# A pairwise-interaction tower on one core: block 0's schedule, the middle products' tiling, and the last block's tail

## What was changed

- Block 0: the look-ups for block 1 sit in rounds 3 to 17 (before: 8 to 28), four of each group's eight one-hot chunks are made by VectorE (before: two), and the turns of the cold groups stand at rounds 0, 6, 11, 17, 23, 32, 41 (before: 2, 8, 12, 17, 23, 33, 42). Ahead of block 0 the table splits and comparisons are interleaved otherwise.
- The cold fields' first rows travel in the same DMA as block 0's ids (before: a second DMA, waited for too); GpSimd still gathers 112 times per block. A fourth looked-up group is provided for in the code, with `WIDE_BLOCKS = ()`: it is used in no block. Group 3's window is doubled.
- The middle products (512 -> 256) are four matmuls of 32 output columns each, in four column tiles, in place of one of 128.
- In the last block VectorE makes the MLP's input in one operation, with a quarter of the samples in each quarter of the partitions; the first MLP layer runs as four row tiles of 128 samples; ScalarE and VectorE share its relu; the middle products run one output half after the other.

```diff
+
+DOUBLE = HOT_GROUPS + 1
+
+
+def chunks(k):
+    return WIDE_CHUNKS if k == WIDE_GROUP else CHUNKS
+
+
+def act_chunks(b, k):
+
+    if b == 1:
+        return 4
+    return 8 if k == WIDE_GROUP else 6
 
 
...
-BITES_FIRST = {**spread_out(0, 8, (6, 3, 3, 3, 3, 6)), **spread_out(1, 17, (15, 9)), **spread_out(2, 23, (9, 3, 3, 3, 3, 3))}
+def at_rounds(ahead, k, places, first=0):
+    return [(i, (ahead, k, first + n)) for n, i in enumerate(places)]
+
+
+BITES_FIRST = {**spread_out(0, 3, (3, 3, 3, 3, 6, 6)), **spread_out(1, 9, (3, 3, 3, 6, 9)),
+               **spread_out(2, 14, (3, 6, 6, 9)), **spread_out(WIDE_GROUP, 18, (3, 6, 3, 6, 6, 6))}
...
-AHEAD = {47: (2, 0, 0), 49: (2, 0, 1), 51: (2, 0, 2)}
-SQUARES_FIRST = {**{at: (1, 0, c) for c, at in enumerate((0, 2, 4, 6, 8, 10))},
-                 **{at: (1, 1, c) for c, at in enumerate((11, 12, 13, 14, 15, 16))},
-                 **{at: (1, 2, c) for c, at in enumerate((17, 19, 20, 21, 23, 24))}, **AHEAD}
-SQUARES_LATER = {**{at: (1, 0, c) for c, at in zip((3, 4, 5), (6, 8, 10))},
-                 **{at: (1, 1, c) for c, at in enumerate((12, 14, 16, 23, 25, 27))},
-                 **{at: (1, 2, c) for c, at in enumerate((35, 37, 39, 41, 43, 45))}, **AHEAD}
-EQUALS_FIRST = {4: (1, 0, 6), 6: (1, 0, 7), 14: (1, 1, 6), 16: (1, 1, 7), 21: (1, 2, 6), 22: (1, 2, 7)}
-EQUALS_LATER = {6: (1, 0, 6), 8: (1, 0, 7), 18: (1, 1, 6), 20: (1, 1, 7), 42: (1, 2, 6), 44: (1, 2, 7)}
-TURNS_FIRST = {FIRST_ROUND[g] - 1: g for g in range(HOT_GROUPS, GROUPS)}
+SQUARES_AHEAD = at_rounds(2, 0, (47, 49, 51))
+SQUARES_FIRST = (at_rounds(1, 0, (0, 1, 2, 3)) + at_rounds(1, 1, (4, 6, 8, 9)) + at_rounds(1, 2, (10, 11, 13, 14)) +
+                 at_rounds(1, WIDE_GROUP, (15, 16, 17, 18)) + SQUARES_AHEAD)
+SQUARES_LATER = (at_rounds(1, 0, (6, 8, 10), 3) + at_rounds(1, 1, (12, 14, 16, 23, 25, 27)) +
+                 at_rounds(1, 2, (35, 37, 39, 41, 43, 45)) + SQUARES_AHEAD)
+EQUALS_FIRST = (at_rounds(1, 0, (1, 2, 3, 5), 4) + at_rounds(1, 1, (8, 9, 10, 11), 4) +
+                at_rounds(1, 2, (13, 13, 14, 15), 4) + at_rounds(1, WIDE_GROUP, (16, 17, 18, 18, 20, 21), 4))
+EQUALS_LATER = at_rounds(1, 0, (8, 10), 6) + at_rounds(1, 1, (18, 20), 6) + at_rounds(1, 2, (42, 44), 6)
+TURNS_FIRST = {0: 3, 6: 4, 11: 5, 17: 6, 23: 7, 32: 8, 41: 9}
 TURNS_LATER = {FIRST_ROUND[g] - 3: g for g in range(HOT_GROUPS, GROUPS)}
 MLP_AFTER = {2: "center", 3: "variance", 6: "normalize", 18: "up_0", 19: "up_1", 20: "up_2", 21: "up_3",
...
+        windows = sb("windows", [P, GROUPS + DOUBLE, BS])
...
         def place(b, g):
-            return g + HOT_GROUPS * (b % 2) if g < HOT_GROUPS else g + HOT_GROUPS
+            return g + DOUBLE * (b % 2) if g < DOUBLE else g + DOUBLE
...
+            sp.dma_start(selector[:, :, :], select).then_inc(select_in, 16)
+            sp.dma_start(vectors_sb[:, :], vectors).then_inc(vectors_in, 16)
...
-            sp.dma_start(w1_sb[:, :], w1).then_inc(mlp_weights_in, 16)
+            for q in range(QUADS):
+                sp.dma_start(w1_sb[C * q:C * (q + 1), :], w1).then_inc(mlp_weights_in, 16)
             sp.dma_start(w2_sb[:, :, :], w2.rearrange("(m p) n -> p m n", p=P)).then_inc(mlp_weights_in, 16)
+            sp.dma_start(last_context_sb[:, :], last_context).then_inc(last_context_in, 16)
...
         @block.gpsimd
         def _(pool):
-            pool.wait_ge(bases_in, 16)
             pool.wait_ge(first_cold_ids_in, 16)
-            pool.tensor_tensor(rows_sb[:, 0, :, :], ids_sb[:, 0, :, :],
-                               bases_sb[:, :, :], ALU.add
-                               ).then_inc(first_rows, 1)
-            pool.wait_ge(first_rows, 1)
-            for b in range(BLOCKS):
-                if b == 1:
-                    pool.wait_ge(later_rows, 1)
-                for g in range(COLD_GROUPS):
-                    if b:
-                        pool.wait_ge(cold_windows, COLD_GROUPS * (b - 1) + g + 1)
-                    for t in range(TURNS):
-                        pool.indirect_dma_start(
-                            x_rows[:, g, t, :], None, cold_rows[:, :],
-                            bass.IndirectOffsetOnAxis(ap=rows_sb[:, b, g, t:t + 1], axis=0)
-                        ).then_inc(gathered[g], 16)
+            pool.tensor_tensor(rows_sb[:, 0, :, :], rows_sb[:, 0, :, :], first_rows, ALU.add).then_inc(first_rows_ready, 1)
+            pool.wait_ge(first_rows_ready, 1)
+            for b, g in GATHERS:
+                if b and g == GATHERED_GROUPS[1][0]:
+                    pool.wait_ge(later_rows_ready, 1)
+                if (b, g) in SAME_BEFORE:
+                    pool.wait_ge(cold_windows, GATHER_NO[SAME_BEFORE[b, g]] + 1)
+                for t in range(TURNS):
+                    pool.indirect_dma_start(
+                        x_rows[:, g - HOT_GROUPS, t, :], None, cold_rows[:, :],
+                        bass.IndirectOffsetOnAxis(ap=rows_sb[:, b, g - HOT_GROUPS, t:t + 1], axis=0)
+                    ).then_inc(gathered[g - HOT_GROUPS], 16)
 
         @block.scalar
         def _(act):
             def split_high(k):
                 act.wait_ge(hot_tables_in[k], 16 * GROUP)
-                act.activation(hot_part(k, 0), hot_stage(k).rearrange("p (c e) -> p c e", e=E), ACT.Copy
...
-            act.dma_start(ids_sb[:, 0, :, :], ids[:, 0, :, :]).then_inc(first_cold_ids_in, 16)
-            act.dma_start(bases_sb[:, :, :], bases).then_inc(bases_in, 16)
-            act.dma_start(first_ids[:, :], hot_ids[:, 0:BS]).then_inc(first_ids_in, 16)
-            act.dma_start(selector[:, :, :], select).then_inc(select_in, 16)
+            def last_mlp():
+
+                b = BLOCKS - 1
+                square_centered(b)
+                take_root(b)
+                act.wait_ge(last_ups, 1)
+                for c in range(M1):
+                    act.activation(a1[:, c, 0:2 * LN].rearrange("p (q b) -> p q b", q=2),
+                                   t_ps[:, 0, :, c * LN:(c + 1) * LN], ACT.Relu, bias=const("b1", c)).then_inc(a1_ready, 1)
+                for m in range(M2):
+                    middle_relu(b, m, t_ps[:, 2, m, :])
+                store_out(b)
+
+            act.dma_start(ids_sb[:, 0:2, :, :], ids[:, 0:2, :, :]).then_inc(first_cold_ids_in, 16)
+            act.dma_start(first_ids[:, :], hot_ids[0:len(HOT), 0:BS]).then_inc(first_ids_in, 16)
             act.dma_start(hot_ids_sb[:, :], hot_ids.rearrange("f (c n) -> (f c) n", n=HOT_IDS_N)
                           ).then_inc(all_hot_ids_in, 16)
             act.dma_start(matrices_sb[:, :], matrices).then_inc(matrices_in, 16)
-            act.dma_start(ids_sb[:, 1:, :, :], ids[:, 1:, :, :]).then_inc(later_cold_ids_in, 16)
...
             prepare_first_ids()
+            convert(0)
             split_high(0)
             split_middle(0)
-            convert(0)
+            split_high(1)
+            convert(1)
+            split_middle(1)
             store_hot_ids()
-            split_high(1)
-            split_middle(1)
-            convert(1)
             split_high(2)
+            split_middle(2)
             evacuate_hot(0, 0)
-            split_middle(2)
...
+            def compare_first(k, first, end):
+                for c in range(first, end):
+                    compare_ids(k, c)
+
+            dve.wait_ge(vectors_in, 16)
+            compare_first(0, 0, 2)
             split_rest(0)
+            compare_first(0, 2, 4)
             split_low(0)
-            dve.wait_ge(vectors_in, 16)
-            for k in range(HOT_GROUPS):
-                if k + 1 < HOT_GROUPS:
-                    split_rest(k + 1)
-                for c in range(CHUNKS):
-                    compare_ids(k, c)
-                if k + 1 < HOT_GROUPS:
-                    split_low(k + 1)
+            compare_first(0, 4, 6)
+            split_rest(1)
+            compare_first(0, 6, CHUNKS)
+            split_low(1)
+            compare_first(1, 0, 4)
+            split_rest(2)
+            compare_first(1, 4, CHUNKS)
+            split_low(2)
+            compare_first(2, 0, CHUNKS)
             for b in range(BLOCKS):
                 for i in range(NR):
...
-                        compare_ids(*equals(b)[i])
+                    for q, c in equals(b).get(i, ()):
+                        compare_ids(q, c)
             norm(BLOCKS - 1)
+            dve.wait_ge(normed, BLOCKS)
+            dve.wait_ge(last_context_in, 16)
+            dve.scalar_tensor_tensor(last_z[:, :], normed_sb[:, :], const("gamma"), last_context_sb[:, :], ALU.mult, ALU.add
+                                     ).then_inc(last_z_ready, 1)
+            dve.wait_ge(last_ups, 1)
+            for c in range(M1):
+                dve.tensor_scalar(a1[:, c, 2 * LN:4 * LN].rearrange("p (q b) -> p q b", q=2),
+                                  t_ps[:, 1, :, c * LN:(c + 1) * LN], const("b1", c), 0.0, ALU.add, ALU.max
+                                  ).then_inc(last_a1_ready, 1)
 
         @block.tensor
...
+            def middle(b, m, c, into):
```

(117 more changed lines are left out.)

236 lines of the change are left out of this document (123 added, 113 removed).

## What the kernel has to compute

```python
e = stack([tbl_f[ids[:, f]] for f in range(40)], axis=1)   # 2048 x 40 x 32, f32
for each of the 780 pairs i < j:
    p[:, pair] = sum((e[:, i] @ W[pair]) * e[:, j])          # W[pair] is 32 x 32
h = p @ dense_w + dense_b                                   # 780 -> 16
z = (h - mean(h)) * rsqrt(var(h) + 1e-3) * gamma + beta     # over the 16
x = concat([z, dense_ctx], axis=1)                          # 32 wide
x = relu(x @ W_top1 + b_top1)                               # 32 -> 512
x = relu(x @ W_top2 + b_top2)                               # 512 -> 256
y = x @ W_top3                                              # 256 -> 1
```

## Where the time went without the edit

| | |
|---|---|
| time, median of 3 runs | 649.04 us (648.26 to 654.22) |
| the profiled execution: its own time, its span | 653.95 us, 652.2 us |
| TensorE matmul busy | 614.2 us (94%) |
| VectorE busy | 544.3 us (83%) |
| GpSimd busy | 430.5 us (66%) |
| ScalarE busy | 259.5 us (40%) |
| shares of the chain that ended last | PE 58%, POOL 29%, issue 9% |

### Profiler output for the unedited kernel

The page is one execution under the profiler, slowest core; times in us unless marked ns, Lnnn a source line. Parts: engine busy times, 40 slices in busy tenths (PEclk is TensorE's granted clock), DMA queues, the critical chain, the costliest instruction groups (busy, mean ns, idle before and its releaser), DMA issues.

```text
span 652.2 us, 10996 instructions
## 1 busy us (share of the span) xinstructions
PE 614.2 (94%) x4676; PEld 176.0 (27%) x4676; DVE 544.3 (83%) x512; ACT 259.5 (40%) x189; POOL 430.5 (66%) x453
## 2 busy tenths in 40 slices
PE   2899889989999997999999999999999999999968
PEld 0422222222222221222322222222222232222222
DVE  2979778889999995589989999789989997799930
ACT  4477399560004933416762954525701001000022
POOL 5777777777777777777777777777777777710000
PEclk9979999999999998999999999999999999999978
DMA  5295001210000002020110002000000000000000
GB/s 147 75 256 155 15 15 46 46 14 15 13 14 14 15 14 48 15 45 15 21 38 15 14 15 48 14 14 14 15 14 14 14 14 15 14 4 1 1 1 0
DMA packets 23697, 20.85 MB, mean 32 GB/s; under 512 B 8264, under 2 KB 22756, under 8 KB 23648
## 3 DMA queue, kind: packets, MB, share of 16 engines
q0 software_dynamic: 14336, 7.37, 7.6%
q1 hardware_dynamic: 8312, 12.17, 6.8%
q10 hardware_dynamic: 1000, 0.60, 0.4%
HBM read 20.05 MB, written 0.06 MB: 31 GB/s over the span
## 4 chain that ended last, share of the span: by engine, by line
PE 58%; POOL 29%; issue 9%; DMA 1%; DVE 1%; ACT 1%; ACTq 0%; DVEq 0%; POOLq 0%
POOL x_rows L380 28%; PE t_ps L654 25%; PE h_ps L667 20%; PE misc_ps L638 4%; PE misc_ps L704 4%; PE t_ps L704 1%; PE t_ps L693 1%; DVE products L551 1%; PE misc_ps L712 1%; PE misc_ps L693 1%; DMA x_rows<-in_cold_rows,rows_sb 1%; DMA bases_sb<-in_bases 1%; ACT z_cat L451 0%; DVE sq_sb L562 0%; PE misc_ps L683 0%
## 5 line engine op out<-in xcount | busy, mean ns | idle before, releaser
L551 DVE TENSOR_TENSOR products<-t_ps,windows 128x1024 f32<-128x1024 f32 (+1 forms) x424 | 488.9, 1206 | 62.2 <-PE t_ps L654 59.5
L380 POOL DMA_INDIRECT x_rows<-in_cold_rows,rows_sb x448 | 429.9, 960 | 136.5 <-issue 135.9
L654 PE MATMUL t_ps<-windows,w_sb 32*128 32x512 f32 x1680 | 294.9, 648 | 13.0 <-DVE products L551 6.1
L667 PE MATMUL h_ps<-products,dw_sb 128*16 128x512 f32 x1680 | 226.1, 606 | 0.0
L654 PEld LDWEIGHTS t_ps<-windows,w_sb 32*128 32x128 f32 x1680 | 96.8, 186 | 166.9 <-issue 93.1
L418 ACT ACTIVATE one_hot<-hot_ids_h,vectors_sb 125x2048 bf16<-125x2048 f16 x54 | 107.4, 1989 | 12.4 <-PE misc_ps L638 12.3
L423 ACT ACTIVATE one_hot<-one_hot 125x2048 bf16<-125x2048 bf16 x54 | 103.1, 1910 | 1.6
L638 PE MATMUL misc_ps<-one_hot,hot_parts 125*32 125x512 bf16 x1152 | 80.4, 386 | 5.4 <-ACT one_hot L423 2.6
L667 PEld LDWEIGHTS h_ps<-products,dw_sb 128*16 128x16 f32 x1680 | 27.9, 95 | 163.9 <-issue 104.8
L638 PEld LDWEIGHTS misc_ps<-one_hot,hot_parts 125*32 125x32 bf16 x1152 | 33.3, 98 | 70.1 <-issue 49.0
L436 ACT ACTIVATE h_sb<-h_ps,vectors_sb 128x512 f32<-128x512 f32 x4 | 2.7, 687 | 110.2 <-PE h_ps L667 110.2
(11 more groups left out here) (34 smaller groups left out, 76.8 us busy)
## 6 DMA issues: line engine op xcount, KB each, us to landing
x_rows<-in_cold_rows,rows_sb POOLq DMA_INDIRECT x448, 2.4
hot_ids_h<-hot_ids_dram SPq DMA_DIRECT2D x9, 512.0 KB, 5.0
products<-in_tbl SPq DMA_DIRECT2D x12, 125.0 KB
w_sb<-in_w_rows SPq DMA_DIRECT2D x1, 960.0 KB, 15.4
dw_sb<-in_dw SPq DMA_DIRECT2D x4, 228.0 KB, 11.1
w_sb<-in_w_rows SPq DMA_DIRECT2D x1, 896.0 KB, 12.2
w_sb<-in_w_rows SPq DMA_DIRECT2D x1, 704.0 KB, 9.2
dw_sb<-in_dw SPq DMA_DIRECT2D x4, 168.0 KB, 8.7
```

Of the source, the lines that this page charges most:

```text
L380: pool.indirect_dma_start(x_rows[:, g, t, :], None, cold_rows[:, :], bass.IndirectOffsetOnAxis(ap=rows_sb[:, b, g, t:t + 1], axis=0)).then ...
L551: dve.tensor_tensor(products[:, m % RING, at, :], t_ps[:, m % SLOTS, at, :], factor, ALU.mult).then_inc(multiplied, 1)
L654: last = pe.matmul(t_ps[:, m % SLOTS, s % 2, :], w_sb[s * E:(s + 1) * E, i * P:(i + 1) * P], window(b, ROUNDS[i][s][0])[s * E:(s + 1) * E, ...
L667: last = pe.matmul(h_ps[QUAD * s:QUAD * s + D, :], dw_sb[:, UNITS_BEFORE[i] + at, :], products[:, m % RING, s % 2, :], start=(i == 0), sto ...
```

## Expected

GpSimd's gathers were taken to bound the kernel up to round 21 of block 1, then TensorE, then the serial tail. Gather start 0.5, middles 4.8 and tail 5 made 10.3 us off 649.04: 639.0 us, between 634 and 645.

## Measured

The edit saved 2.8% of the run time.

The changed kernel takes 632.74 us (median of 4 runs, 632.13 to 633.59) against 650.88 us for the kernel before (4 runs, 648.26 to 654.22): a ratio of 0.972, 95% interval 0.9666 to 0.9773, and 18.1 us less. (The 649.04 us ahead of the prediction is the median of three of these four runs of the kernel before.) The prediction was 639.0, range 634 to 645.

What follows compares the result with a forecast made beforehand.

Steps and rivals of the forecast that it cites:

- Gathers set the time up to group 7 of block 1, so a faster block 0 gains nothing.: Up to round 21 of block 1: GpSimd's unbroken gathers limit; a faster block 0 only lengthens VectorE's waits, counted as nothing.
- 0.5 us for gathers that start without the second DMA.: Start of GpSimd's gathers: not needing the second DMA was counted as a gain of 0.5 us.
- A landing taken as given: Block 1, group 7's turn: it waits 6.33 us for the gather landing at 255.39 us, taken as GpSimd's limit.
- The rounds behind the wait: After group 7's gather in block 1: TensorE limits in nearly unbroken rounds; only the middles there were given a gain.
- Middles: 24 times 0.2 us.: Blocks 0 to 2's middles, behind the wait or nearly so: column tiles save 0.2 us each, 4.8 us in all.
- The way to a slower kernel that the prediction named: Column-tiled middles that don't overlap take 2 us or more instead of 1.06, adding over 20, about 665 us; slower: 0.05.
- Tail: 5 us.: Last block's serial tail: one VectorE input operation, shorter ups and relus, and an overlapped last product gain 5 us together.
- the last product: End of the tail: the first half of the last product slips under the second relu, gaining 0.8 us.
- I expect more of them to run at 1.2 GHz, for which I take back 2 us: Tail's middles: they start 6 us earlier, but more run at the lower TensorE clock, costing 2 us of that gain.

## Afterwards

### Why the prediction was wrong in size and right in direction

The prediction of 639.0 us took 10.3 us off; the medians gave 18.1 and the traces 21.2. The largest part of the outcome is the last block's tail: putting its old MLP input and first layer (the "ups") back cost 8.0 us, 640.69 against 632.74 us, and 7.4 of it lie in the tail by the trace. Next come the middle products in column tiles (6.0 us more with each as one matmul of 128 columns, 4.4 of it in the blocks by the trace, the rest in the tail, where the clock was low for longer) and the earlier start of GpSimd's gathers (3.8 us when undone, 2.3 by the trace). The parts were undone one at a time and needn't add up.

Two terms were too small, and one was missing. Of the 10.9 us by which the traces passed the sum, 4.6 lie up to the turn (VectorE's transpose) of block 1's group 7, which was to come 0.5 us sooner and came 5.1 sooner; 2.8 lie in the rounds behind it, which had no term; and 3.7 lie in the tail, which was to gain 5 us and gained 8.7. The middles in the blocks gave 0.2 less than their term.

- *Gathers set the time up to group 7 of block 1, so a faster block 0 gains nothing.* The limit was the right one: in both kernels that turn waits for its gather (6.33 us before, 0.56 after, with 2.6 and 3.8 us at the two turns ahead of it). Block 0 finished its rounds 12 us sooner and waited most of that away. With block 0's old places alone put back the kernel took 634.91 us, 2.2 more, so "nothing" may be too little, but no run shows what would earn it. In the one trace of that VectorE reached the turn at 252.40 us and waited for no gather; 2.9 us of this are a slow look-up (matmuls of one-hot rows with a table) ahead of block 0, and look-ups slow by 1.4 to 1.7 us are in three traces with the new places too. Without it VectorE would arrive at about 249.5 (an estimate), ahead of the gather that the changed kernel waited for until 250.28.
- *"0.5 us for gathers that start without the second DMA."* This is the first step that failed. The first gather moved from 6.63 to 3.90 us, 2.73 and not 0.5. The trace of before had the price: GpSimd idled 5.48 us until the first rows, a 56 KB DMA issued at 1.16 us and landed at 5.86, while SyncE was issuing eight table loads of 125 KB; the ids in the other DMA were there at 3.94. In the changed kernel one DMA issued at 0.74 us lands after 2.4 us. With the old order of the first DMAs alone put back (ids and first rows in two, the table loads ahead) the first gather went to 6.27 us, the turn of group 7 from 250.3 to 252.5, and the kernel to 636.52 us.
- *A landing taken as given.* The prediction took the turn's 255.39 us as gather pace, though the chain of waits gave 4.94 us from issue to landing, where 2.4 is the median. A 512 KB load had begun 0.7 us ahead of that gather's issue. In the changed kernel SyncE issues it at 211 us, and the gather lands in 2.4 us; with only that reordered in the kernel before, it landed in 2.3 us. In the traces this is 2.5 of the 5.1 us by which the turn moved; in the timed runs of that one edit it can't be told from zero (ratio 0.9993, 0.9965 to 1.0021). The Trainium skill, in "DMA: Bandwidth & Descriptors", section "Issuing engines are not separate DMA queues", says that DMAs of different engines end up on the same 16 DMA engines and interleave; these two landings agree.
- *The rounds behind the wait* were left out of the sum. Before, TensorE idled 4.7 us, and the 6 us behind the turn of group 7 had a mean granted clock of 0.59. In the changed kernel the waits lie earlier and are shorter. The clock drops behind two of them too (0.66 at 210 to 220 us and again at 230 to 240), but VectorE still came to group 7's turn 0.56 us ahead of its gather, so faster rounds would only have waited longer there; the rounds behind the turn run at 1.00. From that turn to group 8's the trace of after is 4.23 us shorter, 1.4 of it by the middles; the other 2.8 us are a late start of TensorE and the low clock together. No run isolates it.
- *Middles: 24 times 0.2 us.* Right: 1.06 us became 0.86, and blocks 2 and 3 are 1.60 and 1.57 us shorter. With one matmul for each middle the blocks took 4.4 us more. The page "TensorEngine Tiling (Array Packing)" of the Trainium skill, section "Key Properties", says that a change of tiling mode drains TensorE while a change of tile doesn't. This case agrees: a middle behind a contraction, column-tiled as it is, costs 0.2 us less than one of the other shape. The way to a slower kernel that the prediction named, 2 us or more for a middle in tiles that don't overlap, didn't come; by its own terms it would give 669 us or more, and not 665.
- *Tail: 5 us.* The middles did start earlier, by 6.6 us where 6 was forecast, and the last product gave 0.9. The step that failed is "I expect more of them to run at 1.2 GHz, for which I take back 2 us". All 7.19 us of the old ups, and not most of them, had run at that level, and behind the new ones it went the other way: 1.9 us of the middles ran at that level (619.0 to 620.9) where 4.1 had (638.1 to 642.2), and 2.2 us less at half the clock are the 1.1 us that they gained. The idle time ahead of the ups was shorter, 2.2 us where it was 3.8, and this bears on it: with VectorE's input made 1.6 us later the tail grew by 3.9. How long the clock stays down isn't fixed by it, though, as said below, so a part of the 1.1 us may be luck.

### What to carry to other kernels

When an engine works at a fixed pace and others wait for it, its very first instruction is on the path: read what it waits for in the first microseconds, and what the DMA queues are given ahead of that. Read the landing time of the transfer that ends a wait against the median of its kind; if it is twice that, look for the large transfer issued just ahead of it. And when one limit is moved, price the next one: how early the waiting engine was is all that the move can bring.

### What the runs showed of the hardware

- TensorE's clock stayed at 1.2 GHz in the tail for longer behind longer idle times, but the idle time didn't fix it. Behind 2.2 us it was down for 3.4 us in the changed kernel and in that with the old order of the first DMAs, and for 6.8 us in that with block 0's old places, all three with the same code in the tail; with each middle as one matmul it was 6.8 us too. Behind 3.7 us (the input 1.6 us later) it was 10.2 us, and behind 3.8 us with the old ups, which use a single row tile, 13.6 us (615.7 to 629.3), as in the kernel before (628.6 to 642.2), though TensorE had by then run for 10 to 11 us without a break. The Trainium skill, "TensorE: Matmul & The Clock Gate", section "What's actually happening", says that the point of the change is variable from run to run. The three traces with the same tail agree: their tails took 18.4, 18.4 and 19.4 us. What decides it within a run is open. Busy times by window in the tail, with the granted clock behind POOL's columns, of the changed kernel and then with each middle as one matmul:

```profile
618.30:619.90 1.60, 0.91 (x10) 0.29 (x12) 1.52 (x4) 1.52 (x4) 0.00 (x0) 0.50 0.00 0
...
621.20:623.00 1.80, 1.80 (x24) 0.57 (x20) 0.00 (x0) 0.00 (x0) 0.00 (x0) 1.00 0.00 0
```

```profile
623.40:629.00 5.60, 5.58 (x7) 2.50 (x8) 1.04 (x3) 0.95 (x3) 0.00 (x0) 0.50 0.01 3
629.00:630.00 1.00, 1.00 (x3) 0.24 (x3) 0.00 (x0) 0.00 (x0) 0.00 (x0) 0.71 0.00 0
```

- The clock can also fall ahead of the first block: a look-up of 96 matmuls took 5.36 us in the traces of the two kernels and 6.8 to 8.25 in four of the experiments', each time behind a TensorE gap of 2.3 to 2.9 us.
- The kernel before spread over 5.6 us (648.88 to 654.44, 12 runs), the changed one over 1.5 (632.13 to 633.59, 4 runs).
